# Two layer norms folded into centred weights and a scale behind the matmul

## The edit

- x is loaded a second time, with channels on partitions (`xT`), from a transposed copy that the host hands over. The latents are `wdc` x `xT`: the down weights with their mean over the input channels taken out, so that the mean of x falls out. The reciprocal root of each position's variance, made on GpSimd, is written to memory in four-byte elements and read back spread over all partitions (`rbc`); VectorE multiplies it in while it moves the latents out of PSUM. For the first sequence it is spread by TensorE transposes.
- The fills `A xT0` and `A xT1`, their copies on ScalarE and the normalising passes on GpSimd are gone.
- The second norm: `x1` itself is transposed, `w1` is centred, and VectorE scales by the reciprocal root in the instruction that adds the bias, two instructions of 256 columns for one of 512.
- Statistics of x are taken three sequences ahead, in the third step, and not two ahead in the first.
- The transposes of the attention outputs take 113 rows and not 128.
- In the prelude the weights are loaded in another order, and the two feed-forward products are made in the steps of sequence -1, into `pv_ps`.

```diff
+Y_ROWS = 32 * (HQ - 1) + HS + 1
...
-    (3, 0, 1, "A xT0"), (3, 1, 1, "A xT1"), (3, 2, 0, "M 3"), (3, 3, 0, "Y 3"),
+    (3, 2, 0, "M 3"), (3, 3, 0, "Y 3"),
...
-FIRST = ("A xT0", "A xT1", "A down", "A v0", "A v1")
+FIRST = ("A down", "A v0", "A v1")
...
+            def load_xT(b):
+                if b > 0:
+                    sp.wait_ge(filled, fill_no(b - 2 if b > 1 else -2, 0, "A down") + 1)
+                sp.dma_start(xT[:], xT_in[b].rearrange("(c p) t -> p c t", p=P)).then_inc(xT_in_ok, 16)
+
+            def write_rows(b):
+                sp.wait_ge(rs1_ok, b + 1)
+                sp.dma_start(rs[b].rearrange("(t p) -> p t", p=P), rstd[:],
+                             allow_slow_non_contiguous=True).then_inc(rs_out, 16)
+
+            def spread_rows(b):
+                sp.wait_ge(rs_out, 16 * b)
+                sp.wait_ge(emptied, fill_no(b - 2 if b > 1 else -2, 0, "A down") + 1)
+                sp.dma_start(rbc[:], rs[b].partition_broadcast(P)).then_inc(rbc_in, 16)
...
-                if s == 1 and has_batch(k + 3):
-                    load_x(k + 3)
+                if s == 1 and 2 <= k + 2 < NB:
+                    load_xT(k + 2)
+                    spread_rows(k + 2)
+                if s == 3 and has_batch(k + 3):
+                    write_rows(k + 3)
+                if s == 3 and has_batch(k + 4):
+                    load_x(k + 4)
...
-            def norm(b, src, into, mean_var, done, chain, ok, tmp):
-                ve_, rstd_, shift_, nshift_ = tmp
-                wait_apart(pool, done, b + 1, passed)
-                nc.gpsimd.tensor_scalar(ve_[:], mean_var[:, :, 1], 1.0, EPS, ALU.mult, ALU.add)\
-                    .then_inc(chain, 1)
-                pool.wait_ge(chain, b * 4 + 1)
-                nc.gpsimd.tensor_tensor(rstd_[:], ve_[:], half[:], ALU.pow).then_inc(chain, 1)
-                pool.wait_ge(chain, b * 4 + 2)
-                nc.gpsimd.tensor_tensor(shift_[:], mean_var[:, :, 0], rstd_[:], ALU.mult).then_inc(chain, 1)
-                wait_apart(pool, chain, b * 4 + 3, passed)
-                nc.gpsimd.tensor_scalar(nshift_[:], shift_[:], -1.0, 1.0, ALU.mult, ALU.mult)\
-                    .then_inc(chain, 1)
-                wait_apart(pool, chain, b * 4 + 4, passed)
-                for t in range(NT):
-                    last = nc.gpsimd.tensor_scalar(into[:, t, :], src[:, t, :], rstd_[:, t:t + 1],
-                                                   nshift_[:, t:t + 1], ALU.mult, ALU.add)
-                last.then_inc(ok, 1)
-
-            def norm1(b):
-                norm(b, xin, xn, mv, mv1, pool1, xn_ok, (ve, rstd, shift, nshift))
-
-            def norm2(b, par):
-                norm(b, x1[par], xn2, mv2, mv2_ok, pool2, xn2_ok, (ve2, rstd2, shift2, nshift2))
+                rows1(1)
+
+            def reciprocal_root(b, variance, done, chain, ok, tmp, into):
+                pool.wait_ge(done, b + 1)
+                nc.gpsimd.tensor_scalar(tmp[:], variance, 1.0, EPS, ALU.mult, ALU.add).then_inc(chain, 1)
+                pool.wait_ge(chain, b + 1)
+                nc.gpsimd.tensor_tensor(into[:], tmp[:], half[:], ALU.pow).then_inc(ok, 1)
+
+            def rows1(b):
+                if b == 1:
+                    pool.wait_ge(rows_mm, 1)
+                elif b > 1:
+                    pool.wait_ge(rs_out, 16 * (b - 1))
+                reciprocal_root(b, mv[:, :, 1], mv1, pool1, rs1_ok, ve, rstd)
+
+            def rows2(b):
+                wait(pool, f_out, 2 * b)
+                reciprocal_root(b, mv2[:, :, 1], mv2_ok, pool2, rs2_ok, ve2, rstd2)
...
-                copy_out(-2, 0, "A xT0", xnT[:, 0, :])
-                copy_out(-2, 0, "A xT1", xnT[:, 1, :])
-                copy_out(-2, 0, "A down", downT[:])
+                act.wait_ge(prep_mm, 1)
+                nc.scalar.activation(wdc[:], pv_ps[:, 0:CT * P].rearrange("p (t n) -> p t n", t=CT), ACT.Copy)\
+                    .then_inc(centred, 1)
+                act.wait_ge(rows_mm, 1)
+                nc.scalar.activation(rbc[:], s_ps[:, 2, :], ACT.Copy).then_inc(rbc_in, 16)
...
+            def latents(k):
+
+                dve.wait_ge(filled, fill_no(k, 0, "A down") + 1)
+                dve.wait_ge(rbc_in, 16 * (k + 2 if k >= 0 else 1))
+                nc.vector.tensor_tensor(downT[:], sh_ps[:], rbc[:], ALU.mult).then_inc(emptied, 1)
+
+            def centre_w1():
+                dve.wait_ge(w1_in, 16)
+                for t in range(CT):
+                    last = nc.vector.bn_stats(wstats[:, t, :], w1T[:, t, :])
+                last.then_inc(w1_stat, 1)
+                dve.wait_ge(w1_stat, 1)
+                for t in range(CT):
+                    last = nc.vector.bn_aggr(wmv[:, t, :], wstats[:, t, :])
+                last.then_inc(w1_stat, 1)
+                dve.wait_ge(w1_stat, 2)
+                for t in range(CT):
+                    last = nc.vector.tensor_scalar(w1c[:, t, :], w1T[:, t, :], wmv[:, t, 0:1], 1.0, ALU.subtract,
+                                                   ALU.mult)
+                last.then_inc(centred, 1)
...
+                dve.wait_ge(rs2_ok, b + 1)
                 dve.wait_ge(f_full, b * 2 + (f + 1))
-                nc.vector.tensor_tensor(hb[:, f], last_bank(b, f).rearrange("p (t c) -> p t c", t=2),
-                                        bias_b[:], ALU.add).then_inc(f_out, 1)
+                for t in range(2):
+                    last = nc.vector.scalar_tensor_tensor(hb[:, f, t], last_bank(b, f)[:, C * t:C * (t + 1)],
+                                                          rstd2[:, 2 * f + t:2 * f + t + 1], bias_b[:, t], ALU.mult,
+                                                          ALU.add)
+                last.then_inc(f_out, 1)
...
+                    if (k, s, i) == (-1, 3, 0):
+                        prep(3, m1T[:], pv_ps[:].rearrange("p (t c) -> p t c", t=CT))
+                    if (k, s, i) == (-1, 3, 9):
+                        prep(4, wf[:], pv_ps[:].rearrange("p (t c) -> p t c", t=CT))
...
-                    if ahead and (s, i) == (0, 0):
-                        stats1(k + 2, [0, 1])
-                    if ahead and (s, i) == (0, 1):
-                        stats1(k + 2, [2, 3])
-                    if ahead and (s, i) == (0, 2):
-                        aggregate(k + 2, stats, stat1, mv, mv1)
+                        aggregate(k - 1, stats2, stat2, mv2, mv2_ok, rs2_ok)
+                    if a and (s, i) == (0, 2):
+                        latents(k)
+                    if ahead and (s, i) == (2, 1):
+                        stats1(k + 3, [0, 1])
+                    if ahead and (s, i) == (2, 2):
+                        stats1(k + 3, [2, 3])
+                    if ahead and (s, i) == (2, 3):
+                        aggregate(k + 3, stats, stat1, mv, mv1, rs1_ok)
...
+                pe.wait_ge(wd_in, 16)
+                pe.wait_ge(cen_ok, 1)
+                for m in range(CT):
+                    for c in range(CT):
+                        last = mm(pv_ps[:, P * m:P * (m + 1)], cen[:, (c + m) % 2, :], wd[:, c, :], start=c == 0,
+                                  stop=c == CT - 1)
+                last.then_inc(prep_mm, 1)
+                pe.wait_ge(wqk_in, 16 * N_QK)
                 for c in range(CT):
                     last = mm(st_ps[0:L, 0, 0:L], wuq[:, c, :], wuk[:, c, :], start=c == 0, stop=c == CT - 1)
                 last.then_inc(prep_mm, 1)
+                pe.wait_ge(centred, 1)
+                fill(-2, 0, "A down", (0, 1))
                 pe.wait_ge(prep_out, 1)
                 mm(st_ps[L:P, 1, 0:C], gqk[:], wdq[:], start=True, stop=True).then_inc(prep_mm, 1)
+                pe.wait_ge(consts, 1)
+                pe.wait_ge(rs1_ok, 1)
+                for t in range(NT):
+                    last = nc.tensor.transpose(s_ps[:, 2, P * t:P * (t + 1)], rstd[:, t:t + 1].to_broadcast([P, P]),
+                                               ident[:])
+                last.then_inc(rows_mm, 1)
...
+            def first_product():
+                pe.wait_ge(centred, 2)
                 pe.wait_ge(f_in, 16 * N_F)
                 for m in range(CT):
                     for c in range(CT):
-                        last = mm(s_ps[:, 2, C * m:C * (m + 1)], wa1[:, c, P * m:P * (m + 1)], w1T[:, c, :],
+                        last = mm(pv_ps[:, C * m:C * (m + 1)], wa1[:, c, P * m:P * (m + 1)], w1c[:, c, :],
                                   start=c == 0, stop=c == CT - 1)
                 last.then_inc(prep_mm, 1)
+
+            def second_product():
...
-                if name[:3] == "A x":
-                    if i == 0:
-                        pe.wait_ge(xn_ok, k + 3)
-                    for t in range(NT):
-                        last = nc.tensor.transpose(to[:, P * t:P * (t + 1)], xn[:, t, P * i:P * (i + 1)],
-                                                   ident[:])
-                elif name == "A down":
+                if name == "A down":
```

(107 more changed lines are left out.)

54 lines of the change are left out of this document (16 added, 38 removed).

## The computation

```python
def attn(x):                       # x: (32, 512, 256), normalised
    k_eff = (W_dq.T @ W_uq.T @ W_uk).reshape(16, 16, 64)
    v_eff = (W_uv.T @ W_o.T).reshape(64, 16, 16).transpose(1, 0, 2)
    c_kv = x @ W_dkv.T
    q = (x @ W_dq.T @ W_uq.T).reshape(B, T, 16, 16).transpose(0, 2, 1, 3)
    q_lat = einsum('bhtd,hdl->bhtl', q, k_eff)
    a = softmax(causal(einsum('bhtl,bsl->bhts', q_lat, c_kv) / 4))
    ctx = einsum('bhts,bsl->bhtl', a, c_kv)
    return einsum('bhtl,hld->bhtd', ctx, v_eff)    # heads side by side

x = x + attn(layernorm(x))
x = x + tanh(layernorm(x) @ weight @ aux_weight1 @ aux_weight2 + bias)
```

## The kernel as it stood

| | before |
|---|---|
| time, median of 3 runs | 1490.91 us |
| profiled execution | 1490.96 us, its span 1489.0 us |
| TensorE matmuls | 1442.2 us busy, 97% of the span |
| TensorE weight loads | 870.9 us, 58% |
| VectorE | 1175.4 us, 79% |
| ScalarE | 1034.1 us, 69% |
| GpSimd | 689.4 us, 46% |
| chain that ended last | TensorE 85%, ScalarE 8%, issue 4%, VectorE 2% |
| DMA | 156.78 MB, mean 105 GB/s |

### One profiled run, no edit

The page is one execution under the profiler, slowest core; times in us unless marked ns, Lnnn a source line. Parts: engine busy times, 40 slices in busy tenths (PEclk is TensorE's granted clock), DMA queues, the critical chain, the costliest instruction groups (busy, mean ns, idle before and its releaser), DMA issues.

```text
span 1489.0 us, 36028 instructions
## 1 busy us (share of the span) xinstructions
PE 1442.2 (97%) x11802; PEld 870.9 (58%) x11802; DVE 1175.4 (79%) x5070; ACT 1034.1 (69%) x2081; POOL 689.4 (46%) x1483
## 2 busy tenths in 40 slices
PE   5999999999999999999999999999999999999995
PEld 2556666656666656665656665656665656665653
DVE  5888787887787887787887787887787887787771
ACT  2676677776677776677776677776677776677763
POOL 2344444554444554444554445554445554445332
PEclk9899999999999999999999999999999999999998
DMA  6243344343344343344343334343334343333220
GB/s 166 85 116 108 95 115 115 97 120 107 95 115 116 95 122 105 97 112 118 94 123 105 97 110 120 93 124 100 102 109 122 91 126 98 104 108 108 76 70 29
DMA packets 171326, 156.78 MB, mean 105 GB/s; under 512 B 21830, under 2 KB 171142, under 8 KB 171142
## 3 DMA queue, kind: packets, MB, share of 16 engines
q1 hardware_dynamic: 171142, 154.50, 36.9%
HBM read 35.32 MB, written 16.78 MB: 35 GB/s over the span
## 4 chain that ended last, share of the span: by engine, by line
PE 85%; ACT 8%; issue 4%; DVE 2%; POOL 1%; DMA 1%; SPq 0%; ACTq 0%; POOLq 0%; DVEq 0%
PE pv_ps L845 20%; PE s_ps L828 17%; PE st_ps L815 15%; PE pv_ps L794 7%; PE st_ps L810 7%; PE s_ps L747 4%; PE sh_ps L766 4%; PE sh_ps L777 4%; ACT probs L527 3%; ACT qpart L497 2%; PE sh_ps L783 2%; PE sh_ps L762 2%; PE sh_ps L770 2%; ACT vv L491 1%; DVE scrap L623 1%
## 5 line engine op out<-in xcount | busy, mean ns | idle before, releaser
L623 DVE CUSTOM_DVE_ANT_0 scrap<-s_ps,causal 128x512 bf16<-128x512 f32 (+3 forms) x2048 | 895.9, 485 | 241.0 <-PE s_ps L828 237.4
L527 ACT ACTIVATE probs<-st_ps 128x512 f32<-128x512 f32 x1280 | 701.2, 610 | 128.8 <-PE st_ps L815 126.7
L828 PE MATMUL s_ps<-ks,qs 96*128 96x512 bf16 (+3 forms) x2048 | 453.7, 302 | 3.2 <-DMA qs<-qpart 1.4
L815 PE MATMUL st_ps<-qs,ks 99*128 99x512 bf16 (+3 forms) x2048 | 446.7, 299 | 0.0
L810 PE MATMUL st_ps<-after,ident_b 128*128 128x256 bf16 (+1 forms) x1280 | 323.2, 253 | 9.2 <-ACT probs L527 8.3
L845 PE MATMUL pv_ps<-probs,vv 128*32 128x512 f32 (+3 forms) x4096 | 302.2, 436 | 0.8 <-ACT probs L527 0.8
L453 POOL TENSOR_TENSOR x<-x,yb 128x256 f32<-128x256 f32 x128 | 93.1, 727 | 382.0 <-DVE yb L636 382.0
L815 PEld LDWEIGHTS st_ps<-qs,ks 99*128 99x128 bf16 x2048 | 201.1, 98 | 94.0 <-issue 10.8
L828 PEld LDWEIGHTS s_ps<-ks,qs 96*128 96x128 bf16 x2048 | 180.8, 97 | 110.9 <-issue 43.8
L845 PEld LDWEIGHTS pv_ps<-probs,vv 128*32 128x32 f32 x4096 | 120.0, 109 | 202.7 <-issue 152.9
L532 ACT ACTIVATE yT<-pv_ps 128x512 f32<-128x512 f32 x128 | 76.5, 598 | 155.5 <-PE pv_ps L845 155.5
(11 more groups left out here) (101 smaller groups left out, 1599.1 us busy)
## 6 DMA issues: line engine op xcount, KB each, us to landing
ks<-kpart SPq DMA_DIRECT2D x384, 128.0 KB, 2.4
qs<-qpart SPq DMA_DIRECT2D x384, 128.0 KB, 2.4
xin<-x SPq DMA_DIRECT2D x32, 512.0 KB, 3.6
x<-x SPq DMA_DIRECT2D x32, 512.0 KB, 4.1
out<-xo SPq DMA_DIRECT2D x64, 256.0 KB, 2.3
qs<-nmT SPq DMA_DIRECT2D x128, 12.0 KB
wa<-w_a SPq DMA_DIRECT2D x2, 256.0 KB, 3.7
woT<-w_oT SPq DMA_DIRECT2D x1, 256.0 KB, 3.4
```

The costliest lines, as they stand in the source:

```text
L527: nc.scalar.activation(probs[p_slot(par, s, 0, u)][:, b, :], st_ps[:, v % DEEP, :], ACT.Exp, scale=SCALE).then_inc(exp_ok, 1)
L623: last = nc.vector.tensor_tensor_reduce(scrap[:, ring(n, i) % DEEP, at:at + w], s_ps[:, ring(n, i) % DEEP, at:at + w], causal[:, T - w:T], ...
L815: last = mm(to[:, at:at + T - P * j], ks[par][0:K_ST, h, P * j:P * (j + 1)], qs[par][0:K_ST, h, P * j:], start=False, stop=True, skip_grou ...
L828: last = mm(s_ps[:, ring(n, i) % DEEP, at:at + P * (j + 1)], qs[to][0:ROWS, h, P * j:P * (j + 1)], ks[to][0:ROWS, h, 0:P * (j + 1)], start ...
```

## Forecast, written ahead of the run

TensorE was taken as the limit; 28 (fills) + 7 (trimming) + 6 (start) + 6 (tail) = 47 us off 1490.9 gave 1444, stated as 1446 us for possible waits on VectorE and ScalarE, range 1432 to 1461.

## On the chip

The change made the kernel slower: 1553.84 us against 1491.62 us, each the median of four executions. The forecast was 1446 us, 1432 to 1461. The changed kernel also varies from run to run (1539.27 to 1567.1 us), where the kernel before stays within 2 us (1490.58 to 1492.55); the profiled execution is the least delayed one, 1539.27 us with a span of 1537.3 us.

What follows compares the result with a forecast made beforehand.

Steps and rivals of the forecast that it cites:

- strongest rival: Shared queue: four-byte root stores and their spreading back delay maxima rows some 2 us a sequence; 62 us more, 1506 us; chance 0.04.
- the 47 us of savings: Whole kernel: 28 us from fills, 7 from trimming, 6 at the start and 6 at the tail, off 1490.9 us.
- TensorE is the limit, so what leaves it leaves the time: Middle of the run: TensorE busy 46.22 of 46.60 us, so work removed from it should shorten the time.
- the two fills of transposes: TensorE, each sequence: removing two fills transposing normalised x saves 0.90 us, about 28 us over 31 sequences.
- The 7 us of trimming: Output transposes, each quarter: 113 columns instead of 128 save 0.05 us a fill, about 7 us over 128, if paid by column.
- 0.7 us more: VectorE, each sequence: takes over the latent copy as a product; at about 39.3 of some 45.5 us it still has room.
- The end: Tail after the last residual: transposes follow at once, the root runs beside them; about 6 us less, perhaps one more.
- The start: Before the first scores: no normalised x or transposes ahead of the latents, weight products moved behind; about 6 us less.
- The sum: Whole kernel: 28 + 7 + 6 + 6 = 47 us off 1490.9, so 1444; stated as 1446 us.

## Looking back

### Why the prediction was wrong

**The main cause.** The store of the reciprocal roots, 512 pieces of four bytes a sequence, made the kernel slow. With the roots stored in 128 pieces of 16 bytes, and nothing else altered (positions then get other positions' roots, the work stays as it was), the kernel took 1477.2 us instead of 1553.84; with the stores left out from the fourth sequence on it took 1481.9 us. Some 75 us of the changed kernel's time hang on 31 stores of 2 KB each. By the counts of packets and the queues' shares, one store costs 528 packets and, by estimate, 4.3 us of all 16 DMA engines. A four-byte store landed 9.6 us after its issue (the median of two, where the later ones were left out), a 16-byte store 1.6 us. The four-byte store is issued just ahead of the output stores and the residual load, and the residual load landed 10.9 us after its issue instead of 4.1; the maxima rows of the next quarter, issued 5 us behind it, came late, and TensorE waited 24 times, 41.7 us in all, in the middle of the profiled run.

The spans of the two traces divide the cost. The kernel with four-byte stores took 1537.3 us and the one with 16-byte stores 1473.8, 63.5 us less. Of these, 57.5 us lie between the first maxima rows and those 29 sequences later, 5.5 us before and 0.5 us behind. In the 57.5 us TensorE was idle for 43.5 us more, and 14.0 us longer at work on the same 10,368 matmuls, at a granted clock of 0.99 in the mean and not 1.00: where it had waited longest (3.45 us), the granted clock of the quarter was 0.79, and its matmuls took 12.79 us instead of 10.34. The waits for the maxima rows are not the only way in which the stores reach the engines. With the load of x put back in the second quarter they were 1.0 us in all, and the kernel still took 1532.62 us, while ScalarE stood for 82.2 us at a releaser that the profile can't name.

The Trainium skill says as much on "DMA: Bandwidth & Descriptors", in the section "Specifications", where 512 bytes is given as the least size for line rate, and in "Rules for kernel authors": "Strided / non-contiguous last dim" "Lowers to one descriptor per element." The trace agrees with the second, with 528 packets a store for 512 elements, and 384 fewer when there are 128 pieces. For the first, a packet of four bytes took 0.13 us by estimate, beside 0.056 us for the mean of the others; but the store of 16-byte pieces, also under 512 bytes, cost nothing that can be measured here, and where the cost begins no run shows.

**The step that failed.** The prediction named this very course as its strongest rival, that the four-byte stores hold up the maxima rows by 2 us a sequence and make it 1506 us, and then set it aside with a chance of 0.04, because the stores are issued behind the maxima rows of their quarter. That is true and no defence: the rows that suffer are those of the next quarter, issued 10.9 us later, with 4.3 us of small packets and 1.5 MB of other transfers between. The queue is shared beyond the quarter. The rival's price was near: 62 us, where the traces have 63.5 (57.5 over 29 sequences is 1.98 us each) and the medians 76.6. Its time of 1506 us was still too low, because it was reckoned with the 47 us of savings, of which the kernel with the 16-byte stores shows 15.2 (1492.43 less 1477.2).

**"TensorE is the limit, so what leaves it leaves the time": right, as long as nothing else stalls it.** The forecast was 28 us from the two fills of transposes and 7 us from 113 columns instead of 128, together 1.1 us a sequence. With the 16-byte stores a sequence in the middle took 43.90 us against 44.72 before, 0.82 us less, some 25 us over 31 sequences. (All comparisons of this paragraph are between the kernel before and the one with the 16-byte stores.) The quarter that lost the fills went from 10.96 to 10.11 us, 0.85 us where 0.90 were forecast for the fills and 0.05 for the trimming. A trimmed fill did shorten, from 0.45 to 0.39 us between its start and the next matmul's; but the other three quarters together took 33.79 us against 33.76. The 7 us of trimming never reached the time, and what replaced them is in the waits. Over 28 sequences in the middle (98.11 to 1326.41 us with the 16-byte stores, 82.65 to 1333.5 before) TensorE was busy 29.4 us less, 1.05 us a sequence, as forecast; but it was idle 6.9 us more, and 6.4 of these are one new wait in each sequence, for a row maximum of VectorE (total, times, longest):

```profile
PE s_ps L905 <- DVE mx L675: 6.4, 28, 0.2
```

Before, no such wait is listed in this stretch. VectorE works 0.97 us more a sequence than before (1047.84 against 1020.77 us over the 28). The forecast gave it 0.7 us more and called that room enough; by the mean it is, but not at this row maximum. What in VectorE's added work makes the maximum late was not tried.

**The end: right.** Six us, perhaps seven, were forecast, as the transposes no longer wait for the normalising. From the start of the last residual to the start of the last products it was 9.58 us before (1467.99 to 1477.57) and is 2.67 us after. The two rows of the changed kernel, with idle time and releaser in brackets:

```profile
1523.71 0.72 POOL L487 TENSOR_TENSOR x<-x,yb 128x256 f32<-128x256 f32 x1 [2.74 <-DVE yb L689]
...
1526.38 3.64 PE L872 MATMUL pv_ps<-wf,x1T 128*128 128x256 f32 x8 [0.74 <-ACT x1T L525]
```

**The start: wrong in its sign.** Six us less were forecast, because no normalising and no transposes stand ahead of the latents. The projections did begin 1.0 us earlier (16.82 against 17.85 us) and the first scores too (28.29 against 29.30), but the first maxima rows went out at 60.62 us instead of 40.89. The changed kernel shows why (start, duration, operation, idle time before it and releaser):

```profile
35.85 0.60 SPq L327 DMA_DIRECT2D rs<-rstd  x1
36.50 0.57 SPq L318 DMA_DIRECT2D xin<-x  x1
44.94 0.34 SPq L333 DMA_DIRECT2D rbc<-rs  x1
...
45.32 0.75 DVE L622 BATCH_NORM_STATS2 stats<-xin 128x6 f32<-128x256 f32 x2 [15.02 <-DMA xin<-x]
...
46.73 0.61 PE L906 MATMUL s_ps<-ks,qs 96*128 96x512 bf16 x1 [15.76 <-DVE mx L676]
...
52.48 3.42 PE L811 MATMUL pv_ps<-w1c,wa 128*128 128x256 f32 x8 [2.85 <-DMA bias_b<-bias]
```

Statistics three sequences ahead put those of the third sequence into VectorE's first quarter, behind one row maximum. Their x is issued at 36.50 us, behind all the stacking and a four-byte store. VectorE works in order, so it stood 15.0 us, and TensorE with it, whose score banks it empties. The four-byte store has a part in this: with 16-byte stores VectorE stood 10.9 us there, and the first maxima rows went out at 55.07 us. Then the first feed-forward product, which moved between the scores, waited 2.85 us more for a bias that it doesn't need. With the stores left out from the fourth sequence on these waits were the same (15.3 and 2.7 us); with the statistics one quarter later and the weights and bias loaded earlier as well, the maxima rows were ready at 40.3 us and the kernel took 1470.83 us. So the 6 us of an earlier start were not there even then: the maxima rows were ready when they had been before. The forecast took the time of the first scores for the time of the start, and did not follow VectorE's and SyncE's order behind them.

**The sum.** The best kernel of this study, without the stores from the fourth sequence on and with the mended start, took 1470.83 us; that is 21.6 us under the 1492.43 us that the kernel before took beside it. It too scales positions by other sequences' roots. The forecast had 47 us. The 7 us of trimming, the 6 us of the start and 3 us of the fills are not in it; and a start that is still 2.6 us late by the first maxima rows, with a VectorE wait of 6.4 us behind them (its first sequence took 48.7 us against 41.8 before), takes most of the rest. The range began at 1432 us and ended at 1461: too low even without the main cause.

### What to carry to other kernels

Look at the pieces of a transfer before its bytes: a store of 2 KB in 512 pieces of four bytes landed in 9.6 us, by estimate with 4.3 us of all DMA engines, where a load of 512 KB lands in 4.1 us. Laying four elements side by side in memory was enough to take the loss away. In this kernel the order of the positions must then be set right elsewhere, as by loading x for the statistics with positions 4p to 4p + 3 on partition p; no run here has that. When a transfer is added to a shared queue, look for the next small one that an engine waits for, also beyond the present stage, and compare its slack with all that now stands ahead. When work is moved earlier in an engine that takes its work in order, look at the first round too: whatever feeds that work must already be there.

### What the runs showed that was not expected

- A four-byte packet took 0.13 us of a DMA engine by estimate, more than twice the 0.056 us of the mean packet, which carries about 1 KB. A store in 16-byte pieces (144 packets) left no mark on the DMA engines' share (43.3% with it, 43.5% without the stores).
- In the kernel with the four-byte stores and the load of x put back in the second quarter, engines stood though no transfer was named: ScalarE waited 82.2 us in 21 waits for a releaser that the profile can't name, VectorE 12.7 us in 4, and SyncE took over 4 us in 14 of 32 sequences to issue one transfer that takes it 0.47 us as a rule. In the changed kernel there were 15.3 us of such waits of ScalarE; without the four-byte stores, or with 16-byte ones, there were none. No run has the load put back and the stores left out, and through what the engines were held stays open.
- The changed kernel's time spreads over 28 us from run to run; without the four-byte stores the spread is 4.9 us, and with 16-byte stores 1.6 us. The stores alone don't make it: with them, and the load of x put back, it is 5.8 us.
